# Mixture-of-experts stage: resident expert weights, and rows turned by VectorE instead of TensorE

## The chip, the cores and the metric

One core of a Trainium2 chip runs the whole kernel. The metric is the device time of one execution in microseconds (us).

## What is computed

The input x has 4 batches of 1024 tokens of 128 channels, in fp32. The output is x plus attention plus a routed feed-forward layer, both of the normalised x:

```
xn = layernorm(x)                                    # per token, 128 channels
q, k, v = heads(xn @ W.T)                            # 16 heads of 8
out_a = softmax(rope(q) @ rope(k).T / sqrt(8)) @ v
g = softmax(xn @ gate_w + gate_b)                    # 8 experts
vals, idx = top_k(g, 2)
h = gelu(xn @ w1[e] + b1[e])                         # 128 -> 256
h = gelu(h @ w2[e] + b2[e])                          # 256 -> 256
y[e] = h @ w3[e] + b3[e]                             # 256 -> 128
out = x + out_a + sum over the two chosen e of vals * y[e]
```

## The kernel before, in words

Each engine has its own program, and semaphores tie them together. Attention is cut into 16 steps (a batch and 4 heads each), and a step into 16 blocks: TensorE makes scores (line 1104), ScalarE takes their exponentials (line 555), TensorE multiplies them with the values (line 1119). Steps 0 to 8 come first; their spare places carry the projections, the routing (`route`, lines 773 to 843) and GpSimd's scatter of normalised rows to `slots_x_d` in DRAM (line 452), sorted by expert. Then attention pauses for the expert loop, and steps 9 to 15 follow, with gathers of the experts' results beside them (line 492).

The expert loop runs over 39 slot tiles of 256 rows. All rows of a tile belong to one expert, whose number stands in `expert_i`. For tile j:

- SyncE loads the tile's rows (`load_rows`, line 288) and its expert's weights `w1`, `w2`, `w3` from DRAM (lines 293, 298, 304), double-buffered by the parity of j, with the expert's number read into a register (`expert_of`).
- TensorE transposes the rows into PSUM (`turn_rows`, line 1137), VectorE copies them to `xsT` (line 873).
- TensorE runs layer 1 (line 1144), ScalarE the first gelu, TensorE layer 2 (line 1152), ScalarE the second gelu (both line 571), TensorE layer 3 (line 1162). VectorE adds the bias `b3` (line 880), and GpSimd stores the tile to `slots_y_d` (line 475).

TensorE's order is written out by hand. One turn of it is layer 1 of tile j+1, the transposes of tile j+2, layer 3 of tile j, layer 2 of tile j+1. In the trace a matmul in fp32 is two instructions, so layers 1, 2 and 3 show as 4, 8 and 8. ScalarE takes a tile's four gelus in order. Ahead of the first it reads the expert's number into a register:

```
e = act.value_load(expert_i[0:1, bass.ds(j, 1)], min_val=0, max_val=E_ - 1)      # line 567
...
ins = nc.scalar.activation(dst[:, par, k, :], src[k][:, 0:ST], ACT.Gelu, bias=bias[:, bass.ds(e, 1), k])
```

VectorE's order in a turn is the copy of tile j+2's rows, a register load (line 876) and the bias addition of tile j. In attention step 8, SyncE loads `b3` (line 331), the weights of tiles 0 and 1 and, once all rows are scattered, their rows. The last block of step 8 also holds the transposes of tiles 0 and 1 (lines 1179 to 1181). `parts`, 32 KB in each partition, holds pieces of the queries and keys until their last store (line 256).

Of the kernel before, what the change touches and what calls it, by code (L numbers as in the profile page):

```python
# [45 lines left out]
ROWS = 4 * D  # L46
VG = C + E_
# [5 lines left out]
def plan_jobs():  # L53
# [18 lines left out]
    for t in range(SPLIT):  # L72
        jobs[(t, MT + 1)] = ("turn", t, 0)
        if t:
# [7 lines left out]
         (2, 15): 11, (3, 2): 12, (3, 3): 13, (3, 4): 14, (3, 5): 15, (3, 6): 16, (3, 7): 17, (3, 10): 18}  # L82

# [8 lines left out]
def build(nc, x, Wq, Wk, Wv, w1, b1, w2, b2, w3, b3, gw, gb, rope_cos, rope_sin, consts, out):  # L92
    ctx = ExitStack()
    with ctx:
# [42 lines left out]
        b1_sb, b2_sb = b12[:, 0], b12[:, 1]  # L137
# [40 lines left out]
        w1_sb = part(0, 512).rearrange("p (a n) -> p a n", a=2)  # L178
        w2_sb = part(512, 1024).rearrange("p (a k n) -> p a k n", a=2, k=2)
        w3_sb = part(1536, 512).rearrange("p (a k n) -> p a k n", a=2, k=2)  # L180
        xs_sb = part(2048, 512).rearrange("p (a k c) -> p a k c", a=2, k=2)
        xsT = part(2560, 512).rearrange("p (a n) -> p a n", a=2)
        h1, h2 = (part(lo, 1024).rearrange("p (a k n) -> p a k n", a=2, k=2) for lo in (3072, 4096))
        y_sb = part(5120, 512).rearrange("p (a k c) -> p a k c", a=2, k=2)
        b3_sb = part(5632, E_ * C).rearrange("p (e c) -> p e c", e=E_)
        gath = part(6656, 2 * GATHER * C).rearrange("p (k c) -> p k c", c=C)
# [12 lines left out]
        def score_slot(j, pair):  # L199
# [3 lines left out]
        xs_ps, y_ps = [bank(0), bank(1)], [bank(6), bank(7)]  # L203
# [10 lines left out]
            w1_in0 w1_in1 w2_in0 w2_in1 w3_in0 w3_in1 xs_in0 xs_in1 xs_turned xsT_made  # L214
# [4 lines left out]
        parts_stored, rot_made, hi_made, again_made, lo_made, sq_made, y_stored, w1_in, w2_in, w3_in, xs_in, rope_loaded = (  # L219
            [S[f"{n}{k}"] for k in range(4 if n == "parts_stored" else 2)] for n in ("parts_stored", "rot_made", "hi_made", "again_made", "lo_made", "sq_made", "y_stored",  # L220
                                                       "w1_in", "w2_in", "w3_in", "xs_in", "rope_loaded"))
# [5 lines left out]
        def _(sp):  # L227
# [54 lines left out]
            def expert_of(j):  # L282
                return sp.value_load(expert_i[0:1, bass.ds(j, 1)], min_val=0, max_val=E_ - 1)
# [6 lines left out]
            def load_w1(j, par, e, first=False):  # L290
                if not first:
                    sp.wait_ge(S["l1_done"], j * 2 - 2)
                sp.dma_start(w1_sb[:, par], w1[bass.ds(e, 1)].rearrange("a p n -> p (a n)")).then_inc(w1_in[par], 16)

            def load_w2(j, par, e, first=False):
                if not first:
                    sp.wait_ge(S["l2_done"], j * 2 - 2)
                sp.dma_start(w2_sb[:, par], w2[bass.ds(e, 1)].rearrange("a (k p) n -> p (a k) n", p=P)).then_inc(w2_in[par], 16)

            def load_w3(j, par, first=False):  # L300
                e = expert_of(j)
                if not first:
                    sp.wait_ge(S["l3_done"], j - 1)
                sp.dma_start(w3_sb[:, par], w3[bass.ds(e, 1)].rearrange("a (k p) n -> p (a k) n", p=P)).then_inc(w3_in[par], 16)


            swaps = {p: job[1] for p, job in JOBS.items() if job[0] == "swap" and job[2]}
            for t in range(SPLIT):
                for j in range(BLOCKS):
# [16 lines left out]
                    if (t, j) == (SPLIT - 1, 2):  # L326

                        sp.wait_ge(S["aux_read"], AUX[("bound",)] + 1)
                        sp.wait_ge(sq_made[0], 2 * B)
                        sp.wait_ge(sq_made[1], 2 * B)  # L330
                        sp.dma_start(b3_sb.rearrange("p e c -> p (e c)"),
                                     b3.rearrange("(a e) c -> a (e c)", a=1).partition_broadcast(P)).then_inc(S["bias_loaded"], 16)
                        sp.wait_ge(S["routed"], 2)
                        for n in range(2):
                            e = expert_of(n)
                            load_w1(n, n, e, True)
                            load_w2(n, n, e, True)
                            load_w3(n, n, True)
# [9 lines left out]
            load_rows(2, 0)  # L348
            load_w1(2, 0, expert_of(2))
            load_w2(2, 0, expert_of(2))  # L350
            with sp.Fori(0, (SLOT_TILES - 3) // 2) as i:
                load_rows(i * 2 + 3, 1)
                e = expert_of(i * 2 + 3)
                load_w1(i * 2 + 3, 1, e)
                load_w3(i * 2 + 2, 0)
                load_w2(i * 2 + 3, 1, e)
                load_rows(i * 2 + 4, 0)
                e = expert_of(i * 2 + 4)
                load_w1(i * 2 + 4, 0, e)
                load_w3(i * 2 + 3, 1)  # L360
                load_w2(i * 2 + 4, 0, e)
            load_rows(SLOT_TILES, 1)
            load_w3(SLOT_TILES - 1, 0)
# [135 lines left out]
        def _(act):  # L499
# [66 lines left out]
            def gelus(j, par):  # L566
                e = act.value_load(expert_i[0:1, bass.ds(j, 1)], min_val=0, max_val=E_ - 1)  # L567
                for ready, signal, src, dst, bias in (("l1_done", "g1_done", h1_ps, h1, b1_sb), ("l2_done", "g2_done", h2_ps, h2, b2_sb)):
# [5 lines left out]
            act.wait_ge(S["routed"], 2)  # L574
            act.wait_ge(S["wT_copied"], 3)
# [19 lines left out]
        def _(dve):  # L595
# [275 lines left out]
            def copy_xsT(j, par):  # L871
                dve.wait_ge(S["xs_turned"], j + 1)
                nc.vector.tensor_copy(xsT[:, par, :], xs_ps[par][:, 0:ST]).then_inc(S["xsT_made"], 1)  # L873

            def finish_y(j, par, first=False):
                e = dve.value_load(expert_i[0:1, bass.ds(j, 1)], min_val=0, max_val=E_ - 1)
                dve.wait_ge(S["l3_done"], j + 1)
                if not first:
                    dve.wait_ge(y_stored[par], (j - par) * 8)
                nc.vector.tensor_tensor(y_sb[:, par], y_ps[par][:, 0:2 * C].rearrange("p (k c) -> p k c", c=C),  # L880
                                        b3_sb[:, bass.ds(e, 1), :].to_broadcast([P, 2, C]), ALU.add).then_inc(S["y_made"], 1)
# [36 lines left out]
            copy_xsT(0, 0)  # L918
            copy_xsT(1, 1)
# [3 lines left out]
            dve.wait_ge(S["bias_loaded"], 16)  # L923
            copy_xsT(2, 0)
            finish_y(0, 0, first=True)
            copy_xsT(3, 1)
            finish_y(1, 1, first=True)
            with dve.Fori(1, (SLOT_TILES - 1) // 2) as i:
                for par in range(2):
                    copy_xsT(i * 2 + (2 + par), par)  # L930
                    finish_y(i * 2 + par, par)
# [73 lines left out]
        def _(pe):  # L1005
# [125 lines left out]
            def in_count(j, par):  # L1131
                return (j - par) * 8 + 16

            def turn_rows(j, par):
                pe.wait_ge(xs_in[par], in_count(j, par))
                for k in range(2):
                    ins = nc.tensor.transpose(xs_ps[par][:, k * P:(k + 1) * P], xs_sb[:, par, k, :], ident)  # L1137
                ins.then_inc(S["xs_turned"], 1)

            def layer1(j, par):  # L1140
                pe.wait_ge(w1_in[par], in_count(j, par))
                pe.wait_ge(S["xsT_made"], j + 1)
                for m in range(2):
                    nc.tensor.matmul(h1_ps[m][:, 0:ST], w1_sb[:, par, m * P:(m + 1) * P],  # L1144
                                     xsT[:, par, :], start=True, stop=True).then_inc(S["l1_done"], 1)

            def layer2(j, par):
                pe.wait_ge(w2_in[par], in_count(j, par))
# [7 lines left out]
            def layer3(j, par):  # L1156
                pe.wait_ge(w3_in[par], in_count(j, par))
# [11 lines left out]
            for t in range(SPLIT):  # L1169
                for j in range(BLOCKS):  # L1170
                    if j < BLOCKS - 1:
                        if (t, j) == (0, 0):
                            pe.wait_ge(S["v0_read"], 2)
                            pe.wait_ge(S["wT_copied"], 3)
                        scores(t, j + 1)
                    elif t < SPLIT - 1:
                        scores(t + 1, 0)
                    else:
# [31 lines left out]
            pe.wait_ge(S["xsT_made"], SLOT_ROOM)  # L1210
# [96 lines left out]
```

## Time and profile before

| what | value |
|---|---|
| median of 3 runs | 702.18 us (698.84 to 702.40) |
| the profiled execution | 698.99 us, span 697.3 us |
| mean granted TensorE clock in it | 0.994 |
| busy: TensorE, ScalarE, GpSimd, VectorE | 89%, 81%, 32%, 29% of the span |

The span runs from the first to the last instruction of the profiled execution. The busy shares are averages over stages with different limits, so each stage is read by itself.

### The profile page before, as it was taken

To read this page: it belongs to the slowest core of one execution; us is meant where nothing else is said; L and a number is where in the kernel's file an instruction comes from. 1 tells how busy PE (TensorE), PEld (TensorE's weight loads), DVE (VectorE), ACT (ScalarE), POOL (GpSimd) and SP (SyncE) were. 2 spreads that over 40 slices of the span, in tenths; PEclk is the share of its full clock that TensorE was granted. 3 is DMA by queue.
4 is the path that set the end of the run, shared out by engine and by line. 5 is a ranking of instruction groups with operands and counts; after the bars stand their busy time and mean duration, and the time that the engine had idled before them with its cause. 6 is when DMAs were issued, how large, how long until landed. Compare 5 with 4: busy or idle time off the path is not lost.

```text
span 697.3 us, 13752 instructions
## 1 busy us (share of the span) xinstructions
PE 623.2 (89%) x4314; PEld 276.6 (40%) x4314; DVE 199.7 (29%) x544; ACT 563.8 (81%) x697; POOL 222.0 (32%) x235
## 2 busy tenths in 40 slices
PE   8689999999999998888999999998888888888885
PEld 5224333222223222227888888884222222222221
DVE  5573356633332232102111212111112120220214
ACT  3689998899999999994444444447999999999995
POOL 3501024228666767300111111113333333324200
PEclk9899999999999999999999999999999999999999
DMA  7792022413442443414666666662212121112204
GB/s 208 213 385 67 31 89 94 152 45 126 150 149 85 158 136 118 148 60 147 189 186 189 189 186 189 195 182 74 61 55 59 62 68 47 54 49 65 70 8 123
DMA packets 74019, 84.73 MB, mean 122 GB/s; under 512 B 7168, under 2 KB 51104, under 8 KB 73984
## 3 DMA queue, kind: packets, MB, share of 16 engines
q1 hardware_dynamic: 67296, 70.03, 32.2%
q0 software_dynamic: 5968, 13.51, 6.3%
q10 hardware_dynamic: 720, 0.71, 0.4%
q8 instruction: 23, 0.38, 0.2%
q14 instruction: 12, 0.10, 0.0%
HBM read 49.76 MB, written 33.42 MB: 119 GB/s over the span
## 4 chain that ended last, share of the span: by engine, by line
PE 48%; ACT 21%; issue 16%; DVE 6%; ACTq 5%; DMA 1%; POOL 1%; DVEq 0%; SPq 0%; POOLq 0%
PE ps L1119 19%; ACT probs L555 18%; PE ps L1152 11%; PE ps L1104 8%; PE ps L1072 4%; ACTq L567 3%; ACT work L571 3%; PE ps L1128 3%; PE ps L1037 1%; DVE o_sb L756 1%; PE ps L1144 1%; PE ps L1162 1%; DVE xn_all L649 1%; DVE stats L612 1%; DMA q_st<-parts 1%
## 5 line engine op out<-in xcount | busy, mean ns | idle before, releaser
L555 ACT ACTIVATE probs<-ps 128x1024 f32<-128x1024 f32 x512 | 481.4, 1041 | 19.6 <-PE ps L1104 12.9
L1119 PE MATMUL ps<-probs,v_st 128*32 128x512 f32 x2048 | 273.6, 606 | 45.0 <-ACT probs L555 33.9
L571 ACT ACTIVATE work<-ps,b 128x256 f32<-128x256 f32 x156 | 69.6, 472 | 92.2 <-PE ps L1152 69.1
L1104 PEld LDWEIGHTS ps<-q_st,k_st 32*128 32x128 f32 x1024 | 49.4, 182 | 224.1 <-ACT probs L555 190.8
L1104 PE MATMUL ps<-q_st,k_st 32*128 32x512 f32 x1024 | 130.2, 498 | 8.6 <-DMA q_st<-parts 3.8
L492 POOL DMA_INDIRECT work<-slots_y_d,slot_i x64 | 60.4, 944 | 121.2 <-PE ps L1119 109.0
L1119 PEld LDWEIGHTS ps<-probs,v_st 128*32 128x32 f32 x2048 | 41.0, 108 | 118.3 <-ACT probs L555 91.2
L1152 PE MATMUL ps<-work 128*128 128x256 f32 x312 | 76.6, 388 | 10.1 <-ACT work L571 9.9
L475 POOL DMA_DIRECT2D slots_y_d<-work x39 | 27.9, 714 | 156.8 <-DVE work L880 151.6
L452 POOL DMA_INDIRECT slots_x_d<-xn_all,slot_i x64 | 62.1, 971 | 46.7 <-PE ps L1119 32.1
L756 DVE COPY o_sb<-ps 128x512 f32<-128x512 f32 x32 | 22.1, 691 | 149.8 <-PE ps L1119 149.7
L1152 PEld LDWEIGHTS ps<-work 128*128 128x128 f32 x312 | 56.1, 189 | 22.4 <-issue 16.0
L873 DVE COPY work<-ps 128x256 f32<-128x256 f32 x40 | 16.9, 424 | 108.6 <-PE ps L1137 108.6
L410 POOL TENSOR_TENSOR work<-work 128x512 f32<-128x512 f32 x15 | 24.1, 1609 | 74.6 <-DVE work L747 63.3
L1162 PE MATMUL ps<-work 128*128 128x128 f32 x312 | 41.3, 275 | 0.3 <-issue 0.3
L1144 PE MATMUL ps<-work 128*128 128x256 f32 x156 | 40.1, 380 | 0.0
L1162 PEld LDWEIGHTS ps<-work 128*128 128x128 f32 x312 | 37.9, 192 | 0.6 <-issue 0.6
L1072 PE MATMUL ps<-work,wT 128*128 128x256 f32 x96 | 33.6, 431 | 0.2 <-DVE work L738 0.2
L1144 PEld LDWEIGHTS ps<-work 128*128 128x128 f32 x156 | 29.6, 190 | 4.8 <-issue 0.8
L429 POOL TENSOR_TENSOR squares<-work 128x512 fp32r<-128x512 f32 x16 | 17.3, 1079 | 39.1 <-PE ps L1047 39.1
L762 DVE RECIPROCAL o_rec<-ps 128x16 f32<-128x16 f32 x32 | 8.2, 257 | 58.0 <-PE ps L1128 58.0
L880 DVE TENSOR_TENSOR work<-ps,work 128x256 f32<-128x256 f32 x39 | 16.6, 424 | 27.8 <-PE ps L1162 27.8
(141 smaller groups left out, 328.5 us busy)
## 6 DMA issues: line engine op xcount, KB each, us to landing
work<-in_L_ffn_w_dram SPq DMA_DIRECT2D x78, 128.0 KB, 2.4
work<-in_L_ffn_w_dram SPq DMA_DIRECT2D x39, 256.0 KB, 3.1
k_d<-parts SPq DMA_DIRECT2D x8, 1024.0 KB, 5.5
q_d<-parts SPq DMA_DIRECT2D x8, 1024.0 KB, 5.0
q_st<-q_d SPq DMA_DIRECT2D x30, 256.0 KB, 2.8
k_st<-k_d SPq DMA_DIRECT2D x30, 256.0 KB, 2.8
slots_x_d<-parts SPq DMA_DIRECT2D x5, 1024.0 KB, 11.7
work<-slots_x_d SPq DMA_DIRECT2D x40, 128.0 KB, 2.7
```

Of the source, the lines that this page charges most:

```text
L452: nc.gpsimd.indirect_dma_start(out=slots_x_d, out_offset=bass.IndirectOffsetOnAxis(ap=slot_i[:, c, i:i + 1].bitcast(U32), axis=0), in_=xn_ ...
L475: pool.dma_start(slots_y_d[bass.ds(j * ST, ST), :].rearrange("(k p) c -> p k c", p=P), y_sb[:, par]).then_inc(y_stored[par], 16)
L492: nc.gpsimd.indirect_dma_start(out=gath[:, GATHER * c + k, :], out_offset=None, in_=slots_y_d, in_offset=bass.IndirectOffsetOnAxis(ap=slot ...
L555: nc.scalar.activation(probs[:, j % PROB_RING, 2 * pair:2 * pair + 2, :], score_slot(j, pair).rearrange("p (h n) -> p h n", h=2), ACT.Exp, ...
L571: ins = nc.scalar.activation(dst[:, par, k, :], src[k][:, 0:ST], ACT.Gelu, bias=bias[:, bass.ds(e, 1), k])
L756: nc.vector.tensor_copy(o_sb[:], o_ps).then_inc(S["o_copied"], 1)
L1072: nc.tensor.matmul(aux_ps[:, 0:HALF // 2], weights(g, swap), xnT[:, b, lo:lo + HALF // 2], start=True, stop=True).then_inc(S["aux_done"], 1)
L1104: ins = nc.tensor.matmul(score_slot(j, h // 2)[:, (h % 2) * HALF:(h % 2 + 1) * HALF], k_st[32 * h:32 * h + ROWS, mt * P:(mt + 1) * P], q_s ...
L1119: ins = nc.tensor.matmul(o_ps[32 * h:32 * h + 32, :], v_st[:, mt, h, :], probs[:, j % PROB_RING, h, :], start=(mt == 0), stop=(mt == MT - 1))
L1144: nc.tensor.matmul(h1_ps[m][:, 0:ST], w1_sb[:, par, m * P:(m + 1) * P], xsT[:, par, :], start=True, stop=True).then_inc(S["l1_done"], 1)
L1152: ins = nc.tensor.matmul(h2_ps[m][:, 0:ST], w2_sb[:, par, k, m * P:(m + 1) * P], h1[:, par, k, :], start=(k == 0), stop=(k == 1))
L1162: ins = nc.tensor.matmul(y_ps[par][:, m * C:(m + 1) * C], h2[:, par, k, m * P:(m + 1) * P], w3_sb[:, par, k, :], start=(k == 0), stop=(k = ...
```

## The change

Weights: `parts` is free after the last store of queries and keys, and all eight experts' weights are loaded into it once, in 24 DMAs spread over blocks 2 to 10 of attention step 8. In the loop VectorE copies the weights of tile j+2 from there into `w_st`, double-buffered: the biases of the gelus and `w1`, `w2` in `stage_front`, `b3` and `w3` in `stage_back`. ScalarE and `finish_y` then use static addresses, and the register load of the expert's number is VectorE's alone, one for each tile.

Rows: SyncE loads them in pairs of tiles, with four DMAs of 32 partitions each in runs of 32 elements (128 B), so that VectorE's transpose in 32x32 blocks gives `xsT` directly. TensorE's transposes and VectorE's copy out of PSUM go.

```
+EXPERT_LOADS = (2, 3, 4, 5, 6, 7, 9, 10)
...
+        w_all = parts[:].bitcast(F32).rearrange("p g s n -> p (g s n)").rearrange("p (e n) -> p e n", e=E_)
...
-            def load_rows(j, par, first=False):
+            def load_rows(pair, par, first=False):
                 if not first:
-                    sp.wait_ge(S["xs_turned"], j - 1)
-                sp.dma_start(xs_sb[:, par], slots_x_d[bass.ds(j * ST, ST), :].rearrange("(k p) c -> p k c", p=P)).then_inc(xs_in[par], 16)
+                    sp.wait_ge(S["xsT_made"], pair * 2 - 2)
+                for c in range(4):
+                    sp.dma_start(xs_sb[32 * c:32 * c + 32, par].rearrange("r k (t c) -> r (k t) c", c=32),
+                                 slots_x_d[bass.ds(pair * (2 * ST), 2 * ST), 32 * c:32 * c + 32].rearrange("(t r) c -> r t c", r=32))\
+                        .then_inc(xs_in[par], 16)
...
-                        sp.wait_ge(S["routed"], 2)
-                        for n in range(2):
-                            e = expert_of(n)
-                            load_w1(n, n, e, True)
-                            load_w2(n, n, e, True)
-                            load_w3(n, n, True)
+                        for k in range(4):
+                            sp.wait_ge(parts_stored[k], 16 * B)
+                    if t == SPLIT - 1 and j in EXPERT_LOADS:
+                        sp.wait_ge(S["scores_done"], t * UNITS + 2 * j)
+                        load_expert(EXPERT_LOADS.index(j))
...
+            with sp.Fori(1, (SLOT_TILES + 1) // 4) as i:
+                load_rows(i * 2, 0)
+                load_rows(i * 2 + 1, 1)
...
-                e = act.value_load(expert_i[0:1, bass.ds(j, 1)], min_val=0, max_val=E_ - 1)
...
-                        ins = nc.scalar.activation(dst[:, par, k, :], src[k][:, 0:ST], ACT.Gelu, bias=bias[:, bass.ds(e, 1), k])
+                        ins = nc.scalar.activation(dst[:, par, k, :], src[k][:, 0:ST], ACT.Gelu, bias=b12_st[:, par, n, k:k + 1])
...
-            def copy_xsT(j, par):
-                dve.wait_ge(S["xs_turned"], j + 1)
-                nc.vector.tensor_copy(xsT[:, par, :], xs_ps[par][:, 0:ST]).then_inc(S["xsT_made"], 1)
+            def turn_rows(j, par, pair, first=False):
...
+                if par == 0:
+                    dve.wait_ge(xs_in[pair], (j - 2 * pair) * 16 + 64)
+                if not first:
+                    dve.wait_ge(S["l1_done"], j * 2 - 2)
+                nc.vector.transpose(xsT[:, par, :], xs_sb[:, pair, par]).then_inc(S["xsT_made"], 1)
...
+            def stage_front(j, par, e, first=False):
...
+                if not first:
+                    dve.wait_ge(S["g2_done"], j - 1)
+                nc.vector.tensor_copy(b12_st[:, par], b12[:, :, bass.ds(e, 1), :].rearrange("p l a h -> p l (a h)"))
+                nc.vector.tensor_copy(w_st[:, par, 0:3 * HID], w_all[:, bass.ds(e, 1), 0:3 * HID].rearrange("p a n -> p (a n)"))\
+                    .then_inc(S["wa_made"], 1)
...
+            def stage_back(j, par, e, first=False):
...
+                if not first:
+                    dve.wait_ge(S["l3_done"], j - 1)
+                    dve.wait_ge(S["y_made"], j + 1)
+                nc.vector.tensor_copy(b3_st[:, par], b3_sb[:, bass.ds(e, 1), :].rearrange("p a c -> p (a c)"))
+                nc.vector.tensor_copy(w_st[:, par, 3 * HID:WCOLS], w_all[:, bass.ds(e, 1), 3 * HID:WCOLS].rearrange("p a n -> p (a n)"))\
+                    .then_inc(S["wb_made"], 1)
...
+            dve.wait_ge(S["w_loaded"], 16 * 3 * E_)
+            dve.wait_ge(S["bias_loaded"], 16)
+            for n in range(2):
+                e = expert_of(n)
+                stage_front(n, n, e, True)
+                stage_back(n, n, e, True)
+            for n in range(2):
+                turn_rows(n, n, 0, True)
             copy_o(SPLIT - 1, 1)
...
+            def expert_turn(j, n, first=False):
...
+                par = n % 2
+                e = expert_of(j + 2)
+                turn_rows(j + 2, par, (n + 2) // 2 % 2)
+                stage_front(j + 2, par, e)
+                finish_y(j, par, first)
+                stage_back(j + 2, par, e)
...
             def layer1(j, par):
-                pe.wait_ge(w1_in[par], in_count(j, par))
+                pe.wait_ge(S["wa_made"], j + 1)
                 pe.wait_ge(S["xsT_made"], j + 1)
...
-                        pe.wait_ge(S["exp_done"], SPLIT * UNITS - 1)
-                        turn_rows(0, 0)
-                        turn_rows(1, 1)
...
                     layer1(i * 2 + (1 + k), 1 - k)
-                    turn_rows(i * 2 + (2 + k), k)
                     layer3(i * 2 + k, k)
                     layer2(i * 2 + (1 + k), 1 - k)
```

Layer 2's wait for `w2` goes, and layer 3's wait for `w3` becomes one for `wb_made`.

## Rows read from the trace of the kernel before

**Rows 1.** The page's span in 40 slices, tenths: TensorE, ScalarE, DMA.

```profile
PE   8689999999999998888999999998888888888885
...
ACT  3689998899999999994444444447999999999995
...
DMA  7792022413442443414666666662212121112204
```

**Rows 2.** Busy microseconds, expert loop: TensorE, weight loads, VectorE, ScalarE, GpSimd, clock, DMA.

```profile
318.40:476.80 158.40, 149.68 (x837) 130.05 (x837) 31.91 (x76) 67.83 (x152) 26.44 (x37) 1.00 0.63 183
```

**Rows 3.** Timeline, layer 2 of the first and of the last slot tile.

```profile
318.49 1.97 PE L1152 MATMUL ps<-work 128*128 128x256 f32 x8 [1.50 <-ACT work L571]
...
476.73 1.97 PE L1152 MATMUL ps<-work 128*128 128x256 f32 x8 [0.17 <-ACT work L571]
```

**Rows 4.** Timeline, one slow turn, TensorE and ScalarE.

```profile
401.52 1.97 PE L1152 MATMUL ps<-work 128*128 128x256 f32 x8 [0.17 <-ACT work L571]
...
403.32 1.03 PE L1144 MATMUL ps<-work 128*128 128x256 f32 x4
...
403.62 0.47 ACT L571 ACTIVATE work<-ps,b 128x256 f32<-128x256 f32 x1 [0.39 <-PE ps L1152]
...
404.18 0.38 PE L1137 MATMUL ps<-cst,work 128*128 128x128 f32 x2
...
404.40 1.06 PE L1162 MATMUL ps<-work 128*128 128x128 f32 x8
...
404.84 0.84 ACT L571 ACTIVATE work<-ps,b 128x256 f32<-128x256 f32 x2 [0.75 <-PE ps L1144]
...
405.82 1.97 PE L1152 MATMUL ps<-work 128*128 128x256 f32 x8 [0.36 <-ACT work L571]
```

**Rows 5.** Timeline, the same for a fast turn.

```profile
340.84 1.03 PE L1144 MATMUL ps<-work 128*128 128x256 f32 x4
...
341.14 0.47 ACT L571 ACTIVATE work<-ps,b 128x256 f32<-128x256 f32 x1 [0.39 <-PE ps L1152]
...
341.71 0.38 PE L1137 MATMUL ps<-cst,work 128*128 128x128 f32 x2
...
341.93 1.06 PE L1162 MATMUL ps<-work 128*128 128x128 f32 x8
...
341.98 0.84 ACT L571 ACTIVATE work<-ps,b 128x256 f32<-128x256 f32 x2 [0.36 <-PE ps L1144]
...
342.96 1.97 PE L1152 MATMUL ps<-work 128*128 128x256 f32 x8
```

**Rows 6.** ScalarE's queue, line 567: the register load.

```profile
L567 ACTq TENSOR_LOAD <-expert_i x39: 278/454/633, 312.6 to 474.8; - x39
```

**Rows 7.** VectorE's durations: a copy in SBUF, 512 columns, from PSUM, the register load.

```profile
L681 DVE COPY v_st<-v_all x32: 205/218/1305, 20.9 to 661.9; 128x128 f32<-128x128 f32 x20, 128x128 f32 x12
...
262.55 0.69 DVE L752 TENSOR_TENSOR parts<-work 128x512 fp32r<-128x512 f32 x1
...
L880 DVE TENSOR_TENSOR work<-ps,work 128x256 f32<-128x256 f32 x38 | 16.1, 424 | 24.2 <-PE ps L1162 24.2
...
L876 DVEq TENSOR_LOAD <-expert_i x39: 301/308/556, 321.7 to 477.0; - x39
```

**Rows 8.** DMA in the expert loop: SyncE's queue, and the rows' loads to landing.

```profile
q1 hardware_dynamic: 35376, 24.13, 53.4%
...
work<-slots_x_d SPq DMA_DIRECT2D x37, 128.0 KB, 2.8
```

**Rows 9.** Timeline ahead of the expert loop: SyncE, VectorE, TensorE.

```profile
284.48 0.37 SPq L331 DMA_DIRECT2D work<-in_L_ffn_b_dram  x1
...
298.73 0.90 SPq L288 DMA_DIRECT2D work<-slots_x_d  x2
...
308.24 0.23 DVE L681 COPY v_st<-v_all 128x128 f32<-128x128 f32 x1 [4.12 <-PE ps L1119]
...
315.38 0.73 PEld L1144 LDWEIGHTS ps<-work 128*128 128x128 f32 x4 [0.84 <-issue]
```

More of the change, by code:

```diff
@@ L46 @@
 ROWS = 4 * D
+WCOLS = 4 * HID
 VG = C + E_
@@ L175, in build @@
         t_cos, t_sin, rot = (part(lo, N).rearrange("p (u n) -> p u n", u=2) for lo in (6144, 7168, 8192))
[L178 to L186, printed above, removed]
+        w_st = part(0, 2 * WCOLS).rearrange("p (a n) -> p a n", a=2)
+        w1_sb = w_st[:, :, 0:HID]
+        w2_sb = w_st[:, :, HID:3 * HID].rearrange("p a (k n) -> p a k n", k=2)
+        w3_sb = w_st[:, :, 3 * HID:WCOLS].rearrange("p a (k n) -> p a k n", k=2)
+        w_all = parts[:].bitcast(F32).rearrange("p g s n -> p (g s n)").rearrange("p (e n) -> p e n", e=E_)
+        xs_sb = part(2048, 1024).rearrange("p (a k n) -> p a k n", a=2, k=2)
+        xsT = part(3072, 512).rearrange("p (a n) -> p a n", a=2)
+        h1, h2 = (part(lo, 1024).rearrange("p (a k n) -> p a k n", a=2, k=2) for lo in (3584, 4608))
+        y_sb = part(5632, 512).rearrange("p (a k c) -> p a k c", a=2, k=2)
+        b3_sb = part(6144, E_ * C).rearrange("p (e c) -> p e c", e=E_)
+        b3_st = part(7168, 2 * C).rearrange("p (a c) -> p a c", a=2)
+        b12_st = part(7424, 8).rearrange("p (a l h) -> p a l h", a=2, l=2)
+        gath = part(0, 2 * GATHER * C).rearrange("p (k c) -> p k c", c=C)
         ps = ctx.enter_context(nc.psum_tensor("ps", [P, 4096], F32))
@@ L201, in score_slot @@
             return score_ps[1 + j % 2 if pair else 0]
-        xs_ps, y_ps = [bank(0), bank(1)], [bank(6), bank(7)]
+        y_ps = [bank(6), bank(7)]
         h1_ps, h2_ps = [bank(2), bank(3)], [bank(4), bank(5)]
@@ L213, in build @@
             o_copied norm_chain bound_made flag_made
-            w1_in0 w1_in1 w2_in0 w2_in1 w3_in0 w3_in1 xs_in0 xs_in1 xs_turned xsT_made
+            w_loaded wa_made wb_made xs_in0 xs_in1 xsT_made
             l1_done l2_done l3_done g1_done g2_done y_made y_stored0 y_stored1
@@ L218, in build @@
         S = {n: sem(n) for n in names}
-        parts_stored, rot_made, hi_made, again_made, lo_made, sq_made, y_stored, w1_in, w2_in, w3_in, xs_in, rope_loaded = (
+        parts_stored, rot_made, hi_made, again_made, lo_made, sq_made, y_stored, xs_in, rope_loaded = (
             [S[f"{n}{k}"] for k in range(4 if n == "parts_stored" else 2)] for n in ("parts_stored", "rot_made", "hi_made", "again_made", "lo_made", "sq_made", "y_stored",
-                                                       "w1_in", "w2_in", "w3_in", "xs_in", "rope_loaded"))
+                                                       "xs_in", "rope_loaded"))
         block = ctx.enter_context(nc.Block())
@@ L280, in _, with load_expert @@
                              parts[:, :, 3, :].bitcast(F32)).then_inc(S["x_zeroed"], 16)
-            def expert_of(j):
-                return sp.value_load(expert_i[0:1, bass.ds(j, 1)], min_val=0, max_val=E_ - 1)
-            def load_rows(j, par, first=False):
-                if not first:
-                    sp.wait_ge(S["xs_turned"], j - 1)
-                sp.dma_start(xs_sb[:, par], slots_x_d[bass.ds(j * ST, ST), :].rearrange("(k p) c -> p k c", p=P)).then_inc(xs_in[par], 16)
[L290 to L304, printed above, removed]
+            def load_expert(e):
+                sp.dma_start(w_all[:, e, 0:HID], w1[e]).then_inc(S["w_loaded"], 16)
+                sp.dma_start(w_all[:, e, HID:3 * HID].rearrange("p (k n) -> p k n", k=2),
+                             w2[e].rearrange("(k p) n -> p k n", p=P)).then_inc(S["w_loaded"], 16)
+                sp.dma_start(w_all[:, e, 3 * HID:WCOLS].rearrange("p (k n) -> p k n", k=2),
+                             w3[e].rearrange("(k p) n -> p k n", p=P)).then_inc(S["w_loaded"], 16)
+            def load_rows(pair, par, first=False):
+                if not first:
+                    sp.wait_ge(S["xsT_made"], pair * 2 - 2)
[3 more added lines that the diff above has]
+                        .then_inc(xs_in[par], 16)
             swaps = {p: job[1] for p, job in JOBS.items() if job[0] == "swap" and job[2]}
@@ L345, in _ @@
             load_half(q_st, q_d, SPLIT, 1, S["q1_loaded"])
[L348 to L363, printed above, removed]
+            with sp.Fori(1, (SLOT_TILES + 1) // 4) as i:
+                load_rows(i * 2, 0)
+                load_rows(i * 2 + 1, 1)
             for t in range(SPLIT, STEPS - 1):
@@ L566, in gelus @@
             def gelus(j, par):
-                e = act.value_load(expert_i[0:1, bass.ds(j, 1)], min_val=0, max_val=E_ - 1)
-                for ready, signal, src, dst, bias in (("l1_done", "g1_done", h1_ps, h1, b1_sb), ("l2_done", "g2_done", h2_ps, h2, b2_sb)):
+                for n, (ready, signal, src, dst) in enumerate((("l1_done", "g1_done", h1_ps, h1), ("l2_done", "g2_done", h2_ps, h2))):
                     for k in range(2):
                         act.wait_ge(S[ready], j * 2 + (k + 1))
-                        ins = nc.scalar.activation(dst[:, par, k, :], src[k][:, 0:ST], ACT.Gelu, bias=bias[:, bass.ds(e, 1), k])
+                        ins = nc.scalar.activation(dst[:, par, k, :], src[k][:, 0:ST], ACT.Gelu, bias=b12_st[:, par, n, k:k + 1])
                     ins.then_inc(S[signal], 1)
-            act.wait_ge(S["routed"], 2)
-            act.wait_ge(S["wT_copied"], 3)
             gelus(0, 0)
@@ L869, in make_flag, with expert_of @@
                 nc.vector.tensor_copy(bound_row[:, 0:1], bound_row[:, 1:2]).then_inc(S["aux_read"], 1)
[L871 to L873 removed]
+            def turn_rows(j, par, pair, first=False):
[4 more added lines that the diff above has]
+                nc.vector.transpose(xsT[:, par, :], xs_sb[:, pair, par]).then_inc(S["xsT_made"], 1)
+            def expert_of(j):
+                return dve.value_load(expert_i[0:1, bass.ds(j, 1)], min_val=0, max_val=E_ - 1)
+            def stage_front(j, par, e, first=False):
[11 more added lines that the diff above has]
+                    .then_inc(S["wb_made"], 1)
             def finish_y(j, par, first=False):
[L876 removed]
                 dve.wait_ge(S["l3_done"], j + 1)
+                dve.wait_ge(S["wb_made"], j + 1)
                 if not first:
@@ L922, in _ @@
             normalise(SPLIT - 1, 1)
[L923 to L931, printed above, removed]
+            def expert_turn(j, n, first=False):
[5 more added lines that the diff above has]
+                stage_back(j + 2, par, e)
+            for n in range(4):
+                expert_turn(n, n, n < 2)
+            with dve.Fori(1, (SLOT_TILES - 3) // 4) as i:
+                for n in range(4):
+                    expert_turn(i * 4 + n, n)
+            expert_turn(SLOT_TILES - 3, 0)
+            finish_y(SLOT_TILES - 2, 1)
             finish_y(SLOT_TILES - 1, 0)
@@ L1129, in turn @@
                 ins.then_inc(S["aux_done"], 1)
[L1131 to L1138, printed above, removed]
             def layer1(j, par):
-                pe.wait_ge(w1_in[par], in_count(j, par))
+                pe.wait_ge(S["wa_made"], j + 1)
                 pe.wait_ge(S["xsT_made"], j + 1)
@@ L1156, in layer3 @@
             def layer3(j, par):
-                pe.wait_ge(w3_in[par], in_count(j, par))
+                pe.wait_ge(S["wb_made"], j + 1)
                 pe.wait_ge(S["g2_done"], j + 1)
@@ L1206, in _ @@
                     layer1(i * 2 + (1 + k), 1 - k)
-                    turn_rows(i * 2 + (2 + k), k)
                     layer3(i * 2 + k, k)
                     layer2(i * 2 + (1 + k), 1 - k)
-            pe.wait_ge(S["xsT_made"], SLOT_ROOM)
             pe.wait_ge(S["g1_done"], SLOT_TILES)
```

7 lines of the change are left out of this document (1 added, 6 removed).

## The prediction

> **What bounds the kernel now.** I read the page's slices first [rows 1]. ScalarE is nearly full in attention and at four tenths in slices 19 to 27, where TensorE is at nine: the expert loop. Its totals [rows 2] are 149.7 of 158.4 us for TensorE at full granted clock, 67.8 for ScalarE, 31.9 for VectorE, and DMA at 0.63. TensorE looks like the bound. The timeline tells more. From the first tile's layer 2 to the last's, 38 turns take 476.73 - 318.49 = 158.24 us [rows 3], 4.164 a turn. A slow turn [rows 4], counted from layer 1's start at 403.32: ScalarE's last gelu of layer 2 runs from 0.30 to 0.77, the transposes start at 0.86, layer 3 at 1.08, the pair of gelus of layer 1 at 1.52, and layer 2 at 2.50, 0.14 behind the pair's end. With 1.80 for layer 2 that is 4.30. In a fast turn [rows 5] the pair starts at 1.14 and layer 2 at 2.12, a turn of 3.92. Layer 2 starts 0.14 behind the gelus in both, so each waited for ScalarE. Yet ScalarE stood idle for 0.75 and 0.36 us ahead of its pair, while layer 1 had ended at 1.03. What fills that gap is ScalarE's own queue: the register load of line 567, 278 to 633 ns, median 454 [rows 6]. So the loop is a ring of layer 2, gelu, register load, gelus, layer 2, and the transposes lie inside its shadow.
>
> **The register load on ScalarE goes.** Of the pair's two gelus the first needs the first half of layer 1, two of its four instructions. Four start within 0.86, so one every 0.215; the last starts at 0.645 and ends at 1.03, so one lasts 0.385, and the second ends at 0.60, seen 0.14 later at 0.74. ScalarE is busy until 0.77. The second gelu needs all of layer 1, at 1.03 + 0.14 = 1.17, and ends at 1.64; layer 2 could start at 1.78. Taking just 0.28 off the fast turn gives 1.84. ScalarE's side of the turn is thus 1.80 + 1.78 to 1.84 = 3.58 to 3.64.
>
> **The transposes on TensorE go.** They take 0.22 (1.08 - 0.86). Layer 3 then waits for the last gelu, 0.77 + 0.14 = 0.91, not 0.86. Its eight instructions of 128 columns start one every 0.11, as the two transposes do, so TensorE is free at 0.91 + 0.88 = 1.79. TensorE's side is 3.59. The two sides are level, and I take 3.64, the upper end, as two nearly equal limits meet. The floor is TensorE with no wait at all, 1.80 + 0.86 + 0.88 = 3.54; the ceiling, if the queue keeps 0.1 of its work on registers, is 3.75. The saving is 38 x (4.164 - 3.64) = 19.9 us, between 15.7 and 23.7.
>
> **VectorE's new turn.** It loses a copy of 0.42 and gains copies and the transpose. The durations are 0.42 for 256 columns from PSUM and 0.69 for 512 in SBUF, 0.27 more for 256 more [rows 7]. Hence 0.96 for the 768 columns of `w1`, `w2` and 0.42 for `w3`; 0.22 for `b3` by the copy of 128 columns; 0.2 at most for the gelus' biases; 0.42 for `finish_y`; 0.31 for the register load. If the copies in SBUF run at twice that rate, the large one is nearer 0.5. No row shows a 32x32 transpose. Below, it is 0.22, the copy of half its columns; above, four times the copy from PSUM of as many, 1.7. I take 0.42, since it reads and writes as many elements as the copy it replaces. Sum 2.95, and some 0.4 for waits between them: 3.4, under 3.64, but not by much. In place: `stage_front(j+2)` waits for the last gelu, 0.91, and ends at about 2.2; layer 1 of tile j+2 wants it at 3.64. `finish_y(j)` waits for layer 3 (1.97), ends at 2.6, and the store behind it has a turn and more. `stage_back` ends at 3.3, the register load and the transpose at 4.0, and the next last gelu comes at 4.55. So it costs nothing while VectorE's turn stays under 3.64; above that every tenth costs 3.8 us.
>
> **Row loads.** SyncE's issues of weights in the loop go, and with them their queue of waits for layers 1 to 3. A pair of tiles is now 2048 packets of 128 B in four DMAs. In the loop a packet costs 0.534 x 158.4 x 16 / 35376 = 0.0383 us on a mean of 682 B [rows 8]. By bytes, 128 B would cost 0.007; at an unchanged price 0.038. At that price a pair takes 2048 x 0.038 / 16 = 4.9 us and its two stores of 512 packets 1.2, 6.1 of the 7.3 that a pair has; at the lower one 2.1. I take the middle. Latency: the rows landed after 2.8 us [rows 8], so four issues of 0.4 to 0.5 (two took 0.90 [rows 9]), 2.8 and 4.9 make up to 9.7 us. The load waits for the transpose of tile 2p-3 and serves that of 2p, three turns or 10.9 us later. It is hidden, by little at the upper price.
>
> The Trainium skill (DMA: Bandwidth & Descriptors, opening table) speaks against this load: transfers below 512 B are not at line rate, as the DMA engine then reads, modifies and writes. No row here shows runs of 128 B. By that rule the term would not be nothing but the surplus over 7.3 us a pair, which is the slower rival below.
>
> **Ahead of the loop.** Eight experts are 4.19 MB, 24 issues. At the 183 GB/s of the loop [rows 2] they need 22.9 us. From 284.5, where SyncE issues `b3` [rows 9], plus two blocks, they are in at about 311; at twice that rate well before. VectorE has nothing after 308.5 [rows 9] but this staging: twice 0.31 + 0.2 + 0.96 + 0.22 + 0.42, and two transposes, 5.1 us. Layer 1 starts at 315.38. If the weights land at 308, it ends at 313.6 and costs nothing; at 311 it ends at 316 and costs 0.7 us. Bounds 0 and 3 us; I take 0, because ScalarE's last exponentials set 315.38. The transposes in step 8's last block lie in TensorE's wait for them and give nothing. The loop's end stays: last gelu, table load, first exponential of step 9.
>
> **Sum.** 698.99 - 19.9 = 679.1 us against the profiled execution, 697.3 of it span and 1.7 around it. The median of the runs shown is 702.18, 3.2 above that execution; I put the median at 681.
>
> **The rivals.** *Only the transposes' gap is won* (0.15). If something other than the register load fills the 0.36 to 0.75, say the waits and address work around it, a turn gains the 0.22 at most: 8.4 us, 692. For it: even the shortest load leaves 0.08 of the gap unexplained. Against: the gap varies as the load's duration does.
> *VectorE becomes the bound* (0.08). A transpose of 1.0 instead of 0.42 makes its turn 4.0: 6.2 us saved, 694. It is slower than before from 4.16 on.
> *Nothing is won* (0.05): the removed work is hidden and the ring finds another wait of its size: 700.
> *The row loads bind, slower* (0.10). Place: the 16 DMA engines in the loop. At twice the mean price, 0.077 us a packet, a pair takes 9.8 + 1.2 = 11.0 us, a turn 5.5, and the kernel 38 x 1.34 = 51 us more, 752. It decides from (2 x 4.164 x 16 - 512 x 0.038) / 2048 = 0.055 us a packet on: above it slower, below 0.048 it costs nothing. For it: four times the packets for the same rows. Against: the queue loses all packets of the weights, and the mean price is already that of packets five times as long.
>
> The Trainium skill (DMA: Bandwidth & Descriptors, latency table) puts a tensor load at a floor of about 600 ns. The rows here have a median of 454 [rows 6], so the trace is below it; with 600 as a typical load the turn before would have been near 4.3, and the measured 4.164 decides.
>
> **Numbers.** The forecast (turn 3.54 to 3.75, time 675 to 687) has 0.62. The range 675 to 695 adds the first two rivals and leaves out most of the other two. Differences within 0.5%, about 3.5 us, can't be told from no change. Faster 0.84: the forecast, the first rival and most of the second; same 0.06; slower 0.10.
>
> **What would show it.** Right: turns of 3.6 to 3.7 between the starts of layer 2, ScalarE's pair starting 0.4 or less behind its last gelu with no gap from its queue, layer 3 straight behind layer 1 with 0 to 0.1 idle, VectorE idle in each turn, transposes that never wait for a load. Wrong: TensorE's layer 1 waiting for VectorE (`wa_made` or `xsT_made`), a transpose of over 0.7 us, VectorE's transpose waiting for DMA, DMA share rising in the loop, or a first layer 1 later than 315.4. Steps 0 to 8 and 9 to 15 should keep their length.

## The result, and the profile after

The changed kernel takes 672.58 us (median of 8 runs, 671.78 to 674.27), the kernel before 700.75 us beside it (8 runs, 698.19 to 702.40): ratio 0.960, 95% interval 0.958 to 0.962. The profiled execution of the changed kernel took 674.08 us, its span 672.4. It ran at a mean granted clock of 0.989, the one before at 0.994. The unprofiled executions of the changed kernel at 0.994 took 671.78 and 671.84 us. All executions of the kernel before at 0.994, with those beside the experiments, took 698.21 to 699.14, so at an equal mean clock the gain is 26.4 to 27.4 us.

The page's slices after, to be read beside [rows 1]:

```profile
PE   8679999999999999888999999997888888888885
PEld 5323433322322222222888888881222222222221
...
ACT  3589898899999999999555555559999999999995
...
DMA  7694014323433333496333333321212111122204
```

The expert loop is shorter, ScalarE has gone from four to five tenths in it, and DMA from six to three. The bulge ahead of it, 9 and 6, is the weights' single load. The stretch of all 38 turns (columns as in [rows 2]), and the first and last tile's layer 2, as in [rows 3]:

```profile
318.40:452.00 133.60, 133.53 (x765) 119.05 (x766) 74.36 (x225) 68.90 (x153) 26.43 (x37) 1.00 0.34 70
```

```profile
318.47 1.99 PE L1162 MATMUL ps<-work 128*128 128x256 f32 x8
...
450.94 1.89 PE L1162 MATMUL ps<-work 128*128 128x256 f32 x8
```

A turn is (450.94 - 318.47) / 38 = 3.486 us, against 4.164. TensorE is busy for 133.53 of 133.60 us. Before it looked just as much like the bound, at 94%; the missing 6% were a wait in every turn. One turn in order of time, TensorE, ScalarE and VectorE:

```profile
381.27 1.89 PE L1162 MATMUL ps<-work 128*128 128x256 f32 x8
...
383.00 1.03 PE L1155 MATMUL ps<-work 128*128 128x256 f32 x4
383.12 0.45 DVE L859 STREAM_TRANSPOSE work<-work 128x256 f32<-128x256 f32 x1 [0.64 <-issue]
383.20 1.34 ACT L555 ACTIVATE work<-ps,work 128x256 f32<-128x256 f32 x3 [0.39 <-PE ps L1162]
...
383.82 0.17 DVE L868 COPY work<-b 128x4 f32 x1 [0.26 <-ACT work L555]
383.86 1.05 PE L1172 MATMUL ps<-work 128*128 128x128 f32 x8
383.95 0.56 DVE L869 COPY work<-parts 128x768 f32 x1
...
384.75 1.89 PE L1162 MATMUL ps<-work 128*128 128x256 f32 x8
385.05 0.42 DVE L886 TENSOR_TENSOR work<-ps,work 128x256 f32<-128x256 f32 x1 [0.54 <-PE ps L1172]
385.63 0.23 DVE L877 COPY work<-work 128x128 f32 x1 [0.16 <-DVE work L886]
385.77 0.29 DVE L878 COPY work<-parts 128x256 f32 x1
```

ScalarE's last gelu of layer 2 and both gelus of layer 1 now follow each other without a gap ("x3", 1.34 us), where [rows 4] has 0.75 between them. Layer 1 starts 1.73 behind layer 2, layer 3 0.86 behind layer 1 and the next layer 2 0.89 behind layer 3, and no row of TensorE has idle time in front. The gelus end at 384.54, 0.21 ahead of layer 2. The first layer 2, at 318.47, does wait for its gelus: it starts 0.05 behind them, and the next layer 1 follows 1.83 behind it and not 1.73. By these figures ScalarE's side of a turn is 0.05 + 1.83 + 0.20 + 1.34 = 3.42 us, which leaves some 0.06 us of room. VectorE's six instructions add up to 2.12 us, and its register load (median 0.31) comes on top. The rows' loads (packets, MB, share of the engines' time; then KB each, us to landing), beside [rows 8]:

```profile
q1 hardware_dynamic: 36423, 4.52, 21.3%
...
work<-slots_x_d SPq DMA_DIRECT2D x68, 64.0 KB, 2.2
```

A packet costs 0.213 x 133.6 x 16 / 36423 = 0.0125 us, and each of a pair's four loads lands 2.2 us (median) after its issue.

The loop's start after the change:

```profile
315.74 1.28 ACT L555 ACT_TABLE_LOAD   x1
...
316.77 1.13 PE L1155 MATMUL ps<-work 128*128 128x256 f32 x4
...
317.51 0.91 ACT L555 ACTIVATE work<-ps,work 128x256 f32<-128x256 f32 x2 [0.48 <-PE ps L1155]
```

A first layer 1 later than 315.4 was named as a sign of being wrong, and here it is at 316.77. The edit did not put it there. The first exponential of attention is already 1.50 us later (26.54 against 25.04), behind stretches of half granted clock that make up 10.2 us near the start of this execution (12.3 to 15.7 and 25.9 to 32.8) and 6.8 in the one before (23.8 to 30.6). From the first exponential to layer 1 it takes 290.2 us after and 290.3 before. The experiments with only ScalarE's bias edit and with only the earlier table load, on the kernel before, show the same late first exponential (26.3) in their profiles, and those with the transposes or the load back, on the kernel after, do not (24.7 to 24.8).

### The profile page after: what moved, and what is told of

It is laid out like the page before. It is cut to its first block, busy times and chain, and to the rows that moved or that the text cites. A ratio compares the mean times of both kernels' runs of the same rounds, so it can differ in the third digit from the quotient of the medians.

```text
span 672.4 us, 12951 instructions
## 1 busy us (share of the span) xinstructions
PE 608.0 (90%) x4234; PEld 264.3 (39%) x4234; DVE 243.2 (36%) x699; ACT 565.1 (84%) x696; POOL 222.5 (33%) x235
## 4 chain that ended last, share of the span: by engine, by line
PE 57%; ACT 19%; issue 13%; DVE 6%; DMA 1%; POOL 1%; ACTq 1%; DVEq 0%; SPq 0%; POOLq 0%
PE ps L1139 19%; ACT probs L540 19%; PE ps L1162 10%; PE ps L1124 8%; PE ps L1172 5%; PE ps L1155 5%; PE ps L1092 4%; PE ps L1148 3%; PE ps L1057 1%; DVE o_sb L738 1%; DVE xn_all L631 1%; DVE stats L594 1%; DMA q_st<-parts 1%; PE ps L1051 1%; DMA x_all<-in_L_attn_x_dram 1%
## 5 line engine op out<-in xcount | busy, mean ns | idle before, releaser
L555 ACT ACTIVATE work<-ps,work 128x256 f32<-128x256 f32 x156 | 70.7, 474 | 65.6 <-PE ps L1162 65.1
L1162 PE MATMUL ps<-work 128*128 128x256 f32 x312 | 73.9, 380 | 0.1
L1155 PE MATMUL ps<-work 128*128 128x256 f32 x156 | 40.1, 380 | 0.0
L859 DVE STREAM_TRANSPOSE work<-work 128x256 f32<-128x256 f32 x39 | 17.2, 444 | 23.5 <-issue 22.8
```

Of the source, the lines that this page charges most:

```text
L1162: ins = nc.tensor.matmul(h2_ps[m][:, 0:ST], w2_sb[:, par, k, m * P:(m + 1) * P], h1[:, par, k, :], start=(k == 0), stop=(k == 1))
```

## The experiments

All times are beside runs of the kernel before on the same chip (median 700.35 us for the first four, 700.16 us for the others). A turn is always the distance of the first and last tile's layer 2, divided by 38.

**Only the register load taken off ScalarE** (kernel before, weights by DMA, transposes on TensorE):

```diff
-                e = act.value_load(expert_i[0:1, bass.ds(j, 1)], min_val=0, max_val=E_ - 1)
-                        ... bias=bias[:, bass.ds(e, 1), k])
+                        ... bias=b12_st[:, par, n, k:k + 1])
             def copy_xsT(j, par, first=False):
+                b = dve.value_load(expert_i[0:1, bass.ds(j, 1)], min_val=0, max_val=E_ - 1)
+                if not first:
+                    dve.wait_ge(S["g2_done"], j - 1)
+                nc.vector.tensor_copy(b12_st[:, par], b12[:, :, bass.ds(b, 1), :].rearrange("p l a h -> p l (a h)"))
```

> The kernel before with one edit: VectorE copies the gelus' biases of each tile to a fixed place, and ScalarE reads no register. Weights still come by DMA and TensorE still transposes. Theory (the ring through ScalarE's register load set the turn of 4.16 us, and TensorE bounds it without): the turn falls to 3.49 + 0.22 for the transposes = 3.71 us, 38 turns save 17 us, and with 1.4 us at the first gelu the time is about 682 us. Rival (the transposes or the weights' transfers held the loop): the turn stays over 4.0 us and the time over 694 us.

Measured: 684.81 us, ratio 0.978 (0.974 to 0.981). The first and last layer 2, and what TensorE's weight loads wait for in 325 to 445 us (total, times, longest):

```profile
318.38 1.97 PE L1154 MATMUL ps<-work 128*128 128x256 f32 x8 [0.19 <-ACT work L571]
...
464.06 1.89 PE L1154 MATMUL ps<-work 128*128 128x256 f32 x8
```

```profile
PEld ps L1139 <- DMA work<-slots_x_d: 7.3, 18, 2.1
```

The turn falls to 3.834 us. Twenty of the 38 turns are 3.70 to 3.71, as the theory has it. The others hold a new wait, which the theory missed, up to 1.9 us in a turn of 5.59: TensorE's transposes wait for rows. In SyncE's queue the rows' issue stands behind the weights' issues, which wait for layers 1 to 3 (in one turn w2's at 402.08 and the rows' at 402.66). The time is 2.8 us above the theory's. The mechanism holds, and this small edit gives 15.5 of the 28 us.

**The register load back on ScalarE**, with addressed biases, and **the load back with its value unused**, both in the kernel after:

```diff
+                e = act.value_load(expert_i[0:1, bass.ds(j, 1)], min_val=0, max_val=E_ - 1)     # both
...
-                        ... bias=b12_st[:, par, n, k:k + 1])
+                        ... bias=b12[:, n, bass.ds(e, 1), k])                                   # the first alone
```

> The kernel after with ScalarE's register load and its addressed biases put back; all else as after. Theory: the ring returns and hides whatever TensorE has less to do, turn 4.1 to 4.16 us, time 696 to 699 us. Rival (the parts of the gain add up, each by itself): only the load's 0.45 us a turn comes back, turn 3.94 us, time about 690 us. Second rival (the load did not matter): 673 us.

> The kernel after with the register load put back on ScalarE, its value unused: the biases keep their fixed place. Theory (the load's latency is the cost, the address work behind it a small part): turn 3.9 to 4.05 us, time 689 to 695 us. Rival (the address work of the biases, which splits the wait from the gelu, is the cost): turn under 3.6 us, time under 677 us.

Measured: 695.94 us, ratio 0.995 (0.993 to 0.997), and 688.72 us, ratio 0.985 (0.982 to 0.987). In the first, the load and one turn of ScalarE and TensorE:

```profile
L552 ACTq TENSOR_LOAD <-expert_i x39: 275/366/572, 312.2 to 470.4; - x39
```

```profile
401.03 1.03 PE L1158 MATMUL ps<-work 128*128 128x256 f32 x4
401.33 0.47 ACT L556 ACTIVATE work<-ps,b 128x256 f32<-128x256 f32 x1 [0.39 <-PE ps L1165]
...
402.38 0.84 ACT L556 ACTIVATE work<-ps,b 128x256 f32<-128x256 f32 x2 [0.57 <-PE ps L1158]
...
403.27 1.99 PE L1165 MATMUL ps<-work 128*128 128x256 f32 x8 [0.23 <-ACT work L556]
```

The gap is back, 0.57 us, and TensorE waits for ScalarE again. The turns are (472.19 - 318.00) / 38 = 4.058 and (465.35 - 316.80) / 38 = 3.909 us. So of the 0.678 us that a turn lost, 0.42 come back with the load alone (median 442 ns there), 0.15 more with the addressed biases, and 0.11 do not come back.

The trace of the kernel before shows what the address work is. ScalarE's queue holds register operations of its own at the load's line, and one more ahead of each gelu (the second row is from 312 to 330 us):

```profile
L567 ACTq FUSED_REGOPS  x58: 46/152/178, 313.1 to 475.3; - x58
...
L571 ACTq FUSED_REGOPS  x14: 46/46/57, 316.1 to 329.8; - x14
```

That operation of 46 ns, and not the gelu, carries the wait for the semaphore. So the second gelu of layer 2 starts 0.30 behind layer 1's start with addressed biases, in the kernel before and in the first kernel here, and 0.20 with fixed ones, in the second kernel and in the kernel after. The gelu behind the load starts 0.44 behind the load's end with addressed biases (404.40 to 404.84 in the turn of [rows 4]) and 0.35 with fixed ones. That is twice some 0.10 in a turn; only 0.15 shows, as the loads in the first kernel were shorter (mean 0.39 us, against 0.44 in the second and before). Of the 0.11 that do not come back, 0.04 are again the shorter loads. The other 0.06 lie at layer 2: it starts 0.05 behind the pair of gelus and not 0.14, and the next layer 1 follows it by 1.83 and not 1.80. Layer 2's wait for `w2` is gone in this kernel, but no run isolates it. The additive rival (3.94 us, 690 us) and the full ring (696 to 699) both miss the first kernel, the ring by little.

**The transposes back on TensorE** (kernel after; rows in runs of 512 B, copy out of PSUM):

```diff
-                nc.vector.transpose(xsT[:, par, :], xs_sb[:, pair, par]).then_inc(S["xsT_made"], 1)
+                nc.vector.tensor_copy(xsT[:, par, :], xs_ps[par][:, 0:ST]).then_inc(S["xsT_made"], 1)
...
                     layer1(i * 2 + (1 + k), 1 - k)
+                    turn_rows(i * 2 + (2 + k), k)
                     layer3(i * 2 + k, k)
```

> The kernel after with the rows as before: loads in runs of 512 B, transposes on TensorE, VectorE's copy out of PSUM. Weights and biases as after. Theory (TensorE is the bound of the loop after, without idle time): the transposes' 0.22 us a turn come back in full, turn 3.71 us, time 672.6 + 8.4 = 681 us. Rival (another limit of nearly the same size stands behind TensorE, or the runs of 128 B cost something that goes here): turn up to 3.55 us, time up to 675 us.

Measured: 680.90 us, ratio 0.973 (0.970 to 0.976).

```profile
316.69 1.99 PE L1161 MATMUL ps<-work 128*128 128x256 f32 x8
...
457.55 1.89 PE L1161 MATMUL ps<-work 128*128 128x256 f32 x8
```

3.707 us a turn, 0.221 more than after, in every turn. That is the transposes' whole time, so TensorE sets the pace here and after, and runs of 128 B cost the turn nothing that 512 B would save. Beside the first experiment, also with transposes on TensorE, its turn is 0.127 shorter: that is the late rows' wait, gone with the weights' loads.

**An earlier table load** (kernel before):

```diff
+            nc.scalar.activation(fb[:, 3:4], zeros[:, 0:1], ACT.Gelu)
             gelus(0, 0)
```

> The kernel before with one ScalarE instruction more: a gelu of one column ahead of the first tile's, so that the gelu table is loaded while TensorE still works on the last attention block. Theory (1.4 us of the gain lie at the loop's start, where the table load of 1.28 us came behind layer 1 and now comes ahead of it): the first layer 2 starts 1.3 to 1.4 us earlier after the first layer 1, the time is 0.2% lower, the turns stay at 4.16 us. Rival (the start was not on the path): no difference, ratio 1.000.

Measured: 698.89 us, ratio 0.998 (0.997 to 1.000; 12 runs against 17). The rows of before, then of this kernel:

```profile
315.39 1.13 PE L1144 MATMUL ps<-work 128*128 128x256 f32 x4
...
316.21 1.28 ACT L571 ACT_TABLE_LOAD   x1 [1.87 <-PE ps L1144]
```

```profile
315.60 1.28 ACT L576 ACT_TABLE_LOAD   x1
...
316.63 1.13 PE L1145 MATMUL ps<-work 128*128 128x256 f32 x4
...
318.53 1.75 PE L1153 MATMUL ps<-work 128*128 128x256 f32 x7 [0.29 <-ACT work L571]
```

From the first layer 1 to the first layer 2 it takes 1.90 us instead of 3.10, 1.20 less where 1.3 to 1.4 were expected, and the turns stay at 4.16 us. After the change it is 318.47 - 316.77 = 1.70, and the table load stands at 315.74, ahead of layer 1, with no edit made for it. With addressed biases put back it is 3.01 again and the load is behind layer 1:

```profile
315.81 1.28 ACT L556 ACT_TABLE_LOAD   x1 [1.87 <-PE ps L1158]
```

With the register load but fixed biases it is 1.70, and the table load is at 314.07, ahead of layer 1 at 315.10. So it is the addressed bias that holds the table load behind the wait for layer 1.

**Less room for the row loads** (kernel after):

```diff
-                    sp.wait_ge(S["xsT_made"], pair * 2 - 2)
+                    sp.wait_ge(S["xsT_made"], pair * 2)
```

> The kernel after, in which a pair's row loads wait until the pair before it is turned whole, not one pair less: three turns of room become one, 3.5 us. Theory (128 B packets cost about 0.013 us each, four DMAs land about 2.2 us after their issue, so a pair takes some 3.7 us from the semaphore to the last landing): room and need are nearly level, VectorE's transpose waits a few tenths of a microsecond in every second turn, time 673 to 678 us. Rival (the prediction's price, 9.7 us from issue to landing): 6 us late in every second turn, time over 720 us.

Measured: 679.20 us (675.01 to 683.24), ratio 0.973 (0.970 to 0.975). VectorE's transposes of a pair's second tile and of the next pair's first:

```profile
378.38 0.45 DVE L859 STREAM_TRANSPOSE work<-work 128x256 f32<-128x256 f32 x1 [0.53 <-PE ps L1155]
...
382.92 0.45 DVE L859 STREAM_TRANSPOSE work<-work 128x256 f32<-128x256 f32 x1 [2.17 <-DMA work<-slots_x_d]
```

From the end of the one to the start of the other, with the wait, the issues and the landing in it, it takes 4.1 us. Three turns of room are 10.5. The expectation was right on the order of the price and too low on the effect: the wait is 2.2 us, not some tenths, and the median is 1.2 us above its range. The profile is of the fastest run (675.01 us), and in it TensorE's turn stays at 3.48 us but for the first (3.59) and four of the last seven (3.75 to 4.40); why the other three runs were 4 to 8 us longer was not profiled. So the row loads cost nothing with three turns of room, and some 6 us with one.

**More work for VectorE, and less for TensorE** (kernel after; the second leaves out k = 1 of layer 2's sum):

```diff
+                if not first:
+                    for n in range(2):
+                        nc.vector.transpose(junk[:, n], xs_sb[:, pair, par])
                 nc.vector.transpose(xsT[:, par, :], xs_sb[:, pair, par]).then_inc(S["xsT_made"], 1)
```

```diff
-                    for k in range(2):
+                    for k in range(1):
                         ins = nc.tensor.matmul(h2_ps[m][:, 0:ST], ...
```

> The kernel after with each tile's transpose on VectorE made three times, twice into unused space: 0.8 us more of VectorE's time in a turn. Theory (VectorE is busy 2.1 of 3.49 us and its order has room): it stays hidden, turn up to 3.52 us, time 672 to 674 us. Rival (VectorE was nearly the bound, as the sum of 3.4 us in the prediction had it): its turn is 4.2 us, time about 700 us.

> The kernel after without the second half of layer 2's sum (k = 1 of two), so that TensorE has 0.86 us less to do in a turn; the results of the experts lack that half. Theory (the loop after is bound by TensorE alone): the turn falls by nearly all of 0.86 us until VectorE's order stops it at about 2.8 us: turn 2.6 to 2.9 us, time 640 to 650 us. Rival (another ring stands right behind TensorE's 3.49 us): turn over 3.2 us, time over 662 us.

Measured: 672.77 us, ratio 0.961 (0.959 to 0.963), and 638.86 us, ratio 0.913 (0.911 to 0.914). The second kernel from 325 to 415 us:

```profile
325.00:415.00 90.00, 90.00 (x553) 80.46 (x552) 60.65 (x205) 61.07 (x139) 24.92 (x35) 1.00 0.46 98
```

Two more transposes start VectorE's last one 0.70 us later and cost nothing; the turn stays 3.486. With 0.86 us less on TensorE the turn is (417.92 - 318.26) / 38 = 2.623, lower by exactly what was left out, and TensorE is still busy throughout. The expectation that VectorE's order would stop the turn at about 2.8 us was wrong, and the time is 1.1 us below its range. So VectorE, GpSimd and the DMA set no limit between 3.49 and 2.62 us. ScalarE's ring is not tested by it, since it runs through layer 2 and gets shorter with it; that it stands some 0.06 us behind TensorE is worked out from rows and was not tried by a run.

## Why the prediction was right and wrong

**Right: what bounded the loop.** The ring through ScalarE's register load set the turn, and the transposes lay in its shadow. The first experiment takes the load and the address work off ScalarE and leaves TensorE's work and the transfers as they were, and the turn falls; the two kernels with the load back return most of it and tell the load from the address work. What fills the gap ahead of the pair of gelus is more than the load alone: part of the load lies beside the last gelu, and 0.44 us with register operations follow it. The prediction held 0.08 of the gap for unexplained and counted that for a rival.

**Wrong: the size of the new turn.** The sum had 3.64 us and measured is 3.486, so the loop gave 25.8 us, not 19.9. The steps that failed are the terms of TensorE's side, in "The transposes on TensorE go". Layer 2 was put in at 1.80, as in the rows of before; but there it always started behind a wait. Without one it takes 1.73. Layer 3 was made to wait until 0.91 for the last gelu; it starts at 0.86, since the gelu comes 0.10 earlier once no address work stands ahead of it. With 1.73 + 0.86 + 0.89 = 3.48 nothing is left over. Then the upper of the two level sides, 3.64, was taken, and the stated floor of 3.54 was too high as well, by the same 1.80. ScalarE's side, 3.58 to 3.64 in the sum, comes to about 3.42 in the rows after: its gelus start 0.10 earlier, and from the pair's end over layer 2 to the next layer 1 it takes 0.05 + 1.83 and not 0.14 + 1.80. The two sides are nearly as level as forecast, TensorE's 0.11 lower and ScalarE's 0.16 to 0.22.

**Wrong: the loop's start.** The transposes in step 8's last block gave nothing, as said, but the first gelu's table load was put at no change: 3.10 - 1.70 = 1.4 us, of which the earlier table load alone gives 1.2. The exit gives 0.2 more (4.00 us from the last layer 2 to the first exponential before, 3.82 after).

**The sum put right** is 25.8 + 1.4 + 0.2 = 27.4 us, against 26.4 to 27.4 at an equal mean clock and 28.2 between the medians. The two profiled executions differ by 24.9 only: the one after lost 1.5 us at the kernel's start and 1.2 in attention step 9, both with stretches of half granted clock, and won some 0.2 in the rest of attention.

**The range** took its low end from the floor of 3.54 us and reached up by 14 us for rivals; the time lies 2.4 us below it. The bound that failed is the floor: the measured turn alone puts the sum at 698.99 - 25.8 = 673.2, and the loop's start and exit take 1.6 more.

**VectorE** was priced at 2.95 us of work with the register load, and measures 2.12 + 0.31 = 2.43. The transpose was 0.42 by the choice and 0.445 measured; the copies of weights were 0.96 and 0.42 by rows of operations with two inputs and are 0.56 and 0.29, the faster rate that was named and not taken. It cost nothing, as forecast.

**The row loads.** The price taken lay in the middle, about 0.022 us a packet, with 0.038 as the upper bound; it is 0.0125. The two stores of a pair were counted as 512 packets and 1.2 us; GpSimd's queue had 10.0% of 16 engines for 37 stores, which is 0.86 us for two. The Trainium skill's rule (DMA: Bandwidth & Descriptors, opening table: no line rate below 512 B) fits in direction, since 128 B in 0.0125 us is 10 GB/s for an engine, where the loop before had 682 B in 0.038, 18 GB/s. With the transposes back and the rows in runs of 512 B, a packet of that queue costs 0.117 x 140 x 16 / 9792 = 0.027 us, 19 GB/s. As a cost to this kernel the trace does not bear the rule out: with four times the packets for the rows the DMA share fell from 0.63 to 0.34, because the weights' packets are gone. The rival that drew on it did not come about.

**Ahead of the loop** VectorE's first register load is at 311.6, 3.0 us behind the issue of the last weights (308.61), and its staging ended at 315.5, before layer 1 at 316.77. It took 3.9 us and not 5.1, and cost nothing, as said. Less the 1.50 us by which this execution was late, the weights came at 310.1, near the later of the two times weighed.

**The median** was set 1.9 us above the sum against the profiled execution. The sum put right is 698.99 - 27.4 = 671.6, and the median is 1.0 above it; the medians of both kernels hold executions of different clock, which the last section shows.

## What to carry to other kernels

An engine at 94% busy in a loop need not bound it: look whether each round has one wait, and follow it to the engine that it waits for, and into that engine's own queue, where a register load or address work costs more than it seems. When such a ring opens, price the next bound by its pitch without waits, as durations read behind a wait can be too long (here 1.80 for 1.73 us); and ask which queue the other engines will wait for at the new pace, as the late rows showed in the first experiment. Look at what stands between a wait and the work: here an addressed bias put a register operation there, which started each waiting gelu 0.10 us later and kept the table load of 1.28 us behind the wait.

## What the runs showed of the hardware

The granted clock differs between executions of one kernel. In the profiled execution after, TensorE ran at half speed (1.2 of 2.4 GHz) just behind the loop's end, where before it did not:

```profile
452.00:456.00 4.00, 2.57 (x20) 1.72 (x18) 0.42 (x1) 3.58 (x6) 1.38 (x2) 1.00 0.11 33
456.00:458.00 2.00, 1.71 (x12) 0.24 (x11) 0.00 (x0) 2.00 (x3) 0.24 (x2) 0.50 0.22 66
```

Ahead of it TensorE had been busy for 2.57 of 4 us; in the same place the kernel before had 2.47 of 4 (477.8 to 481.8) and kept its full clock. ScalarE then waited 1.03 us for scores, and step 9 is 1.1 to 1.2 us longer in the profiles that have the fall. The unprofiled runs of the changed kernel go the same way in part: 671.78 and 671.84 us at a mean clock of 0.994 and 674.27 at 0.989, but also 672.38 at 0.987. Whether the denser loop makes the fall likelier is open: of the ten profiles six have it, among them the one with the earlier table load, whose turns are those of before; the kernel before, the one with ScalarE's bias edit alone, the one with the load's value unused and the one with half of layer 2 do not.

A VectorE copy in SBUF with one input ran at 768 columns in 0.56 us and 256 in 0.285, so 0.27 us for 512 more columns. An operation with two inputs in SBUF took 0.69 for 512 columns. VectorE's transpose in 32x32 blocks of 256 columns took 0.445 us.
